# Loading the second weight matrix in quarters and spreading its quantization over the attention steps

**Profiler page.** The page is one execution under the profiler, slowest core; times in us unless marked ns, Lnnn a source line. Parts: engine busy times, 40 slices in busy tenths (PEclk is TensorE's granted clock), DMA queues, the critical chain, the costliest instruction groups (busy, mean ns, idle before and its releaser), DMA issues.

```text
span 3739.9 us, 50994 instructions; the slowest of 8 cores (3707.0 to 3739.9 us)
## 1 busy us (share of the span) xinstructions
PE 3505.9 (94%) x16096; PEld 1558.8 (42%) x16096; DVE 2332.5 (62%) x3057; ACT 1671.6 (45%) x1628; POOL 153.7 (4%) x141
## 2 busy tenths in 40 slices
PE   7989788789888888899999999999999999999999
PEld 3434333334333333334444444444444444444444
DVE  3328788688888898877855555455554556536352
ACT  2008677689878787863333333333333331001010
POOL 1210000000000000013300000000000000000000
PEclk9999899899999999999999999999999999999999
DMA  9432555552334434359886666656666558678682
GB/s 305 141 110 58 137 119 131 109 147 71 95 96 108 131 103 106 100 172 204 208 203 149 164 141 156 157 149 158 144 154 162 144 150 297 235 252 271 232 303 114
DMA packets 522178, 597.07 MB, mean 160 GB/s; under 512 B 354496, under 2 KB 453184, under 8 KB 494784
## 3 DMA queue, kind: packets, MB, share of 16 engines
q1 hardware_dynamic: 516928, 568.64, 53.5%
q0 software_dynamic: 4992, 25.17, 4.5%
HBM read 434.22 MB, written 115.47 MB: 147 GB/s over the span
## 4 chain that ended last, share of the span: by engine, by line
PE 65%; DVE 12%; DMA 10%; issue 7%; ACT 4%; SPq 1%; DVEq 0%; POOL 0%; ACTq 0%; POOLq 0%
PE pS L1169 21%; PE pV L1169 11%; PE pS L1203 7%; PE pV L1049 5%; PE pS L1030 5%; DMA w2raw<-w 4%; PE pV L1203 4%; ACT pring L1827 3%; PE pS L1115 3%; PE pM L949 2%; PE pS L923 2%; DMA hraw<-h_d 2%; DVE tree L1471 2%; PE pS L908 2%; DVE tree L1363 2%
## 5 line engine op out<-in xcount | busy, mean ns | idle before, releaser
L1827 ACT ACTIVATE pring<-pS,betaM 128x1024 bf16<-128x1024 f32 x1024 | 1098.4, 1114 | 303.4 <-PE pS L1030 235.8
L1169 PE MATMUL pS<-xqT,wT 128*128 128x512 bf16 x3744 | 817.7, 379 | 0.0
L1049 PE MATMUL pV<-pring,v_tm 128*128 128x512 bf16 x2048 | 616.4, 386 | 67.5 <-DVE pvraw L1380 42.4
L1030 PE MATMUL pS<-qh,k_fm 128*128 128x512 bf16 x2048 | 621.7, 386 | 58.9 <-ACT pring L1827 57.3
L1169 PEld LDWEIGHTS pS<-xqT,wT 128*128 128x128 bf16 x3744 | 366.3, 98 | 441.5
L1169 PE MATMUL pV<-xqT,wT 128*128 128x512 bf16 x1888 | 419.7, 381 | 3.3 <-DVE rowb L1544 2.6
L1203 PE MATMUL pS<-slab,hq 128*128 128x512 bf16 x1848 | 408.2, 382 | 7.9 <-DMA slab<-w2T_d 4.8
L949 PE MATMUL pM<-xo,wq 128*128 128x512 bf16 x1024 | 389.0, 386 | 20.4 <-DMA wq<-wqb 12.5
L1921 ACT ACTIVATE sgl<-gt,s1a 128x512 f32<-128x512 f32 x176 | 127.1, 722 | 487.4 <-DVE gt L1719 487.4
L1049 PEld LDWEIGHTS pV<-pring,v_tm 128*128 128x128 bf16 x2048 | 198.9, 99 | 324.5 <-issue 107.0
L1030 PEld LDWEIGHTS pS<-qh,k_fm 128*128 128x128 bf16 x2048 | 197.2, 99 | 326.9 <-issue 157.3
(11 more groups left out here) (118 smaller groups left out, 2657.3 us busy)
## 6 DMA issues: line engine op xcount, KB each, us to landing
wraw<-w SPq DMA_DIRECT2D x88, 1024.0 KB, 6.1
slab<-w2T_d SPq DMA_DIRECT2D x128, 704.0 KB, 9.8
w2raw<-w SPq DMA_DIRECT2D x16, 2816.0 KB, 12.2
h_d<-hst SPq DMA_DIRECT2D x176, 256.0 KB, 2.5
hraw<-h_d SPq DMA_DIRECT2D x32, 1408.0 KB, 10.3
stg<-xb SPq DMA_DIRECT2D x32, 1024.0 KB, 12.9
w2T_d<-w2Ts SPq DMA_DIRECT2D x64, 352.0 KB, 2.6
wq<-wqb POOLq DMA_DIRECT2D x32, 512.0 KB, 7.1
```

What stands on the lines that cost most here:

```text
L1030: i = e.matmul(m.pS[k % 2][:, th * 512:(th + 1) * 512], key, m.qh[n % 2][:, th * 512:(th + 1) * 512], start=True, stop=True)
L1049: i = e.matmul(m.pV[:, th * 512:(th + 1) * 512], val, m.pring[:, sl + th * 512:sl + (th + 1) * 512], start=(j == 0), stop=(j == NS - 1))
L1169: i = e.matmul(pGU[s % 3][:, gu * 512:(gu + 1) * 512], m.wT[p % 2][gu][:, c * 128:(c + 1) * 128], m.xqT[:, c * T + k * 512: c * T + (k + 1 ...
L1827: e.activation(m.pring[:, (k % 12) * TG:(k % 12 + 1) * TG], m.pS[k % 2][:], AF.Exp, bias=m.betaM[n % 2][:, kb:kb + 1], scale=1.0).then_inc ...
```

**Old kernel.**

| what | value |
|---|---|
| time, median of 3 runs (lowest to highest) | 3731.64 us (3731.01 to 3735.03) |
| profiled execution: its own time, its span | 3741.76 us, 3739.9 us |
| busy share of the span: PE, DVE, ACT | 94%, 62%, 45% |
| chain that ended last: PE, DVE, DMA, issue, ACT | 65%, 12%, 10%, 7%, 4% of the span |
| of it, the load of `w2raw` | 4% |
| PE idle before the value matmuls, and before the score matmuls (L1049, L1030) | 67.5 us, 58.9 us |
| load of `w2raw` | 16 issues of 2816 KB, 12.2 us to landing (median) |
| maximum of a quarter (L1401), 64 of them | 103.2 us busy, 98.5 us of idle time before, ended by the load |
| second half of rounding a quarter (L1429) | 527 ns each |

**Task.**

```python
scores = jnp.einsum('btkgd,bskd->bkgts', qg, k) * scale + mask
p = jax.nn.softmax(scores, axis=-1)
x = _layernorm(x + _L0_attn_ref(x, ...))

def _quant_dequant(v, axis):            # QMAX = 127
    scale = jnp.maximum(jnp.max(jnp.abs(v), axis=axis, keepdims=True) / QMAX, EPS)
    return jnp.clip(jnp.round(v / scale), -QMAX, QMAX) * scale

gate_up = jnp.einsum('bsh,oh->bso', _ste(x, -1), _ste(w_gate_up, -1))
h = jax.nn.silu(gate) * up
y = jnp.einsum('bsi,oi->bso', _ste(h, -1), _ste(w_down, -1))
x = _layernorm(x + y)
```

**Patch.**

- A block is loaded in four quarters, each with a semaphore of its own. The load of a quarter of the next block is issued when the same quarter of the present block has been rounded, and not after all four.
- A block's maxima stand 6 steps apart instead of 4, its scale 2 steps after the last maximum, and the roundings 7 steps apart instead of 9, beginning at step 24 instead of 16.
- The first room holds eight blocks (before: seven), the second eight (before: nine). Blocks follow each other by 52 steps in the first room as before, by 57 in the second (before: 52); the second room begins at step 490 (before: 496).
- The parked inputs are read back at step 441 (before: 388), and the first load into the second room stands at step 471 (before: 484).

```diff
-    W2A = 7
-    W2P = 52
-    W2S = (0, 4, 8, 12, 14, 16, 25, 34, 43)
+    W2A = 8
+    W2S = (0, 6, 12, 18, 20, 24, 31, 38, 45)
     def w2_first(b):
-        return (496 + W2P * (b - W2A)) if b >= W2A else 24 + W2P * b
+        return 490 + 57 * (b - W2A) if b >= W2A else 24 + 52 * b
-    ld_w2 = m.sem("ld_w2")
+    ld_w2 = m.sems("ld_w2", 4)
-        def load_w2(b):
-            r = w2_room(b)
+        def load_w2(b, j):
+            cols = slice(j * W2C, (j + 1) * W2C)
             elif b == W2A:
                 e.wait_ge(p_q, 2 * H)
             else:
-                e.wait_ge(v_w2q, 4 * b)
-            e.dma_start(out=m.w2raw[r][:],
-                        in_=m.w2_d[b * 128:(b + 1) * 128, :]).then_inc(
-                            ld_w2, 16)
+                e.wait_ge(v_w2q, 4 * b + j - 3)
+            e.dma_start(out=m.w2raw[w2_room(b)][:, cols],
+                        in_=m.w2_d[b * 128:(b + 1) * 128, cols]).then_inc(
+                            ld_w2[j], 16)
-        load_w2(0)
+        for j in range(4):
+            load_w2(0, j)
-            if k == w2_first(W2A - 1) + W2P:
+            if k == w2_first(W2A - 1) + W2S[8] + 8:
                 e.wait_ge(v_w2q, 4 * W2A)
                 e.wait_ge(st_w2, 64 * W2A)
                 e.dma_start(out=m.xo[:, 16384:32768],
                             in_=m.xpark_d).then_inc(ld_xp, 16)
-            if k == w2_first(W2A) - 12:
-                load_w2(W2A)
+            if k == w2_first(W2A) - 19:
+                for q in range(4):
+                    load_w2(W2A, q)
             if k - 1 in w2_at and w2_at[k - 1][1] >= 5:
                 b, i = w2_at[k - 1]
                 turn_w2(b, i - 5)
-                if i == 8 and b + 1 not in (W2A, NC):
-                    load_w2(b + 1)
+                if b + 1 not in (W2A, NC):
+                    load_w2(b + 1, i - 5)
         def w2_max(b, j):
-            e.wait_ge(ld_w2, 16 * (b + 1))
+            e.wait_ge(ld_w2[j], 16 * (b + 1))
```

**Predicted.** The prediction took VectorE to set the attention loop's pace while a block is in work. From 3731.6 us it took 98.5 us of load waits and added back 15 us for other waits: 3648 us, range 3620 to 3690.

**Effect.** The edit saved 3.0% of the run time.

The changed kernel took 3619.04 and 3622.59 us, against 3731.01 to 3735.03 us before: a ratio of 0.9701, 95% interval 0.9677 to 0.9724, so some 112 us less.

A forecast was written before the change was run, and what follows sets the result against it.

The forecast's parts named there:

- The main cause: Attention loop: VectorE's 14 waits for loads of the second weights, 98.5 us, would nearly all go.
- The pace: Attention loop, block in work: VectorE needs 1.18 us a step, TensorE 1.12, so any VectorE wait is lost.
- The lead: Loads of second weights: quarters issued 24 to 27 steps ahead, some 30 us, instead of some 8, about 10 us.
- The term that was mis-sized: Attention loop: waits on masks, queries and at head ends grow, taking back some 15 us.
- The clock and the spacing: Attention loop: wider spacing and the steadier clock may return a few us; not in the sum.
- The way it could have ended slower: Roundings 7 steps apart: transposes back up, 2 us at each of 64 adds 128 us, about 3776; slower: 0.05.
- The read-back of the parked inputs: Attention loop: read back late, 30 steps before use, it could add one wait of some ten us.

**Why the prediction was right.**

**The main cause.** VectorE waited 98.5 us for the loads of the second weights, in 14 waits, and the change ended them; the kernel became some 112 us faster, and the loop lost 120.8 us of 1386.0 in the profile. With quarter loads alone the waits were 1.3 us and the time fell by 2.6%; with the new spacing and rooms alone they were 97.4 us and the time did not move (ratio 0.9992). When the load of the unchanged kernel was held back further, the waits grew by 65.6 us and the time by 67.5 us. A microsecond of this wait costs about a microsecond of the kernel, in both directions. The eight cores of the one profiled execution before show it without any edit: from the core with the shortest waits (84.5 us) to that with the longest (101.7 us), 17.2 us more, the loop grows from 1370.1 to 1386.9 us, 16.8 us.

**The pace.** The forecast reasoned that while a block is in work VectorE needs 1.18 us a step and TensorE 1.12, so that VectorE sets the pace and any wait of it is lost. The conclusion held: the waits were paid in full. The premise, that VectorE is the slower of the two, is not shown. These are the two long stretches with blocks in work, after the change (us; busy time and count of PE, PEld, DVE, ACT, POOL; granted clock; DMA share; GB/s):

```profile
300.00:800.00 500.00, 461.52 (x2145) 200.73 (x2143) 464.13 (x603) 428.29 (x400) 11.55 (x21) 0.99 0.58 132
880.00:1440.00 560.00, 520.06 (x2439) 227.52 (x2437) 519.81 (x673) 486.03 (x454) 7.64 (x14) 1.00 0.44 111
```

For each exponential VectorE (DVE) was busy 1.160 and 1.145 us, TensorE (PE) 1.154 and 1.146, and a step took 1.25 and 1.23. The two engines are level there and neither is full, so busy times do not say which of them sets the pace. What the trace of before shows is the way that a wait takes. Of the 14 waits at the load 13 were longer than 3 us, and after each of them a wait of TensorE ended, at most 4.2 us later; these waits of TensorE come to 95.0 us, those at the load to 97.7. The second longest pair:

```profile
459.10 1.62 DVE L1401 TENSOR_REDUCE qsc<-w2raw 128x1 f32<-128x1408 f32 x1 [14.38 <-DMA w2raw<-w]
463.13 1.01 PE L1049 MATMUL pV<-pring,v_tm 128*128 128x512 bf16 x2 [15.58 <-DVE pvraw L1380]
```

What TensorE wanted stood behind the maximum in VectorE's order: here the copy that empties its accumulator, elsewhere a masked exponential, the squares of the next queries, or the shift that ScalarE needs. No wait of ScalarE in the loop ended with VectorE's sums over the ring, so VectorE's falling behind with the sums is not how the time was lost. Whether a VectorE with much less work would have hidden such a wait was not tested.

VectorE's account of the loop in each run, on the slowest core of its profile (us; loop as between the first and the last exponential; rest = loop - busy - wait; last column the rest as a mean over the eight cores):

| run | loop | VectorE busy | wait at the load | rest | rest, mean |
|---|---|---|---|---|---|
| load held back | 1451.6 | 1141.4 | 164.1 | 146.1 | 143.1 |
| before | 1386.0 | 1139.8 | 98.5 | 147.7 | 145.6 |
| new spacing and rooms alone | 1374.6 | 1139.9 | 97.4 | 137.3 | 137.0 |
| quarters, issued late | 1306.3 | 1140.4 | 28.3 | 137.6 | 135.9 |
| whole loads, rounded earlier | 1299.6 | 1138.6 | 7.1 | 153.9 | 146.9 |
| quarters alone | 1275.2 | 1136.3 | 1.3 | 137.6 | 135.2 |
| quarters and new steps | 1271.5 | 1137.2 | 0 | 134.3 | 129.3 |
| the whole change | 1265.2 | 1136.3 | 0 | 128.9 | 126.5 |

Busy time hardly moves, the rest stays between 129 and 154 us, and the loop follows the wait.

**The lead.** The forecast said that quarters issued 24 to 27 steps ahead leave nearly none of the 98.5 us. They left none on the slowest core, and at most 2.5 us on any other. It is the lead that did it, and not the smaller transfers in themselves: whole blocks issued 17 steps ahead left 7.1 us of waits and gave 2.2 of the 3.0%. Quarters help in a second way, too: issued all together after the last rounding, where the whole load stood, they left 28.3 us, because the first maximum then needs only the first quarter. The Trainium skill, page "DMA: Bandwidth & Descriptors", section "Measured (HBM→SBUF, 128 partitions, SWDGE, issued from GpSimd)", advises batching transfers to 1 MiB or more for at least 75% of the peak rate; its measurements are of transfers issued from GpSimd, and these are issued from SyncE. By that rule the change goes the wrong way, and the rate of one transfer did fall, from 2816 KB in 12.2 us to 704 KB in 5.8. The kernel gained all the same: here the lead, and the time until the first quarter has landed, counted for more than the rate.

**The term that was mis-sized.** The forecast took back 15 us, as "waits on masks, on queries and at head ends grow" when both engines come near their limits. They shrank. VectorE's rest (what is neither work nor the wait at the load) fell from 147.7 to 128.9 us, 18.8 us, and its busy time by 3.5: 98.5 + 18.8 + 3.5 = 120.8. It is not an accident of the core: over the eight cores the rest was 139.7 to 148.2 us before and 121.0 to 132.8 us after. From +15 to -18.8 is 34 us, more than the 28 us between 3648 and the measured 3620: this term put the result at the edge of the range. With quarter loads alone, the spacing unchanged, the rest already fell to 137.6 us. In the rows of the loop, VectorE's waits fell with the load's: before the masks from 17.0 to 12.7 us, before the query norms from 16.8 to 9.7 us. That the engines had to be filled again after every stall, which would make such waits follow from it, is argued and was not isolated. The even spread contributes to it: the mean rest went from 145.6 to 137.0 us with whole loads (and rooms of eight blocks), and from 135.2 to 129.3 us with quarters. Whole loads with the pieces bunched further kept a mean rest of 146.9 us.

**The clock and the spacing.** The forecast said that the wider spacing and the steadier clock "may return a few", and put nothing into its sum for them. The spacing was worth 6 us or so beside quarter loads alone. As for the clock, TensorE's busy time for the same 5451 matmuls fell from 1200.98 to 1172.44 us, with the mean granted clock of the loop going from 0.95 to 0.99. That is 28.5 us of TensorE, but not to be added to the sum: VectorE's account already holds the whole 120.8 us.

**The way it could have ended slower** was that roundings only 7 steps apart, with loads queued between them, back up the transposing DMAs, with some 3776 us as the outcome. They did not: their landing went from 3.6 to 3.8 us (median), and no rounding waited for one. The read-back of the parked inputs, moved 53 steps later, cost no wait that the profile shows either.

**What to carry to other kernels.**

Read a background job's price from the engine it shares with the main loop, inside the loop, and look at what stands behind its waits in that engine's order. If the other engines need that within a few steps, the wait may be paid in full, as it was here, however low the engine's share over the whole kernel (62%). Then look at the lead, in steps, between the issue of a load and its first use, against its time to landing, the worst one and not the median. A buffer freed and refilled piece by piece gets a longer lead in the same room (24 steps and more for 8), and moving the last reader of the buffer earlier got most of the gain without any new transfer (2.2 of 3.0%). Even spacing is a second-order matter: a few us here, and nothing measurable in the slowest core as long as the load was late.

**What the runs showed of the hardware.**

A stall costs TensorE's clock as well. In the kernel before, three stretches around the 22 us wait (same columns as the windows above):

```profile
660.00:672.00 12.00, 12.00 (x57) 5.45 (x56) 10.52 (x15) 11.56 (x12) 1.05 (x2) 1.00 0.84 81
672.00:696.00 24.00, 1.95 (x10) 0.68 (x7) 2.44 (x6) 0.41 (x1) 0.00 (x0) 0.65 0.72 186
696.00:720.00 24.00, 22.18 (x93) 9.12 (x94) 21.48 (x25) 19.05 (x18) 0.00 (x0) 0.86 0.06 23
```

The mean clock granted was 1.00, then 0.65 while TensorE did almost nothing, and 0.86 in the 24 us after work had come back; a mean between the two levels of 1.2 and 2.4 GHz is a mix of both. The first score pair after the wait took 1.01 us where such a pair took 0.59 us before it. The Trainium skill, page "TensorE: Matmul & The Clock Gate", section "HAM oscillation — how this bites in real kernels", says that waits for a DMA inside a loop let the clock fall, so that the next work starts at half speed; this trace agrees, with the numbers just given.

The time to landing of a load varies widely: the same 2816 KB took 10.1 us at best and 27.9 us at worst before. In the 60 us around the worst, a cast of another weight matrix (1024 KB, 22.0 us to landing) and the load of a head's query weights (512 KB, 17.6 us) were issued as well; that they slowed it is likely and was not isolated. A lead sized by the median, 12.2 us, would not have covered it. After the change a quarter took up to 17.0 us on the slowest core, which waited for none, and up to 27.6 us on another, which waited 2.5 us in all; most of the quarters were issued 24 to 32 steps ahead, at about 1.24 us a step.
